# Three gathers between two experts' adds and lots of 107 rows in the expert stages of a hybrid block

**Profile.** How to read it: one execution, slowest core, us unless ns; L and a number is a source line. 1 busy time by engine, 2 the same in 40 slices (tenths; PEclk the granted TensorE clock), 3 DMA queues, 4 the chain that set the end, 5 groups by cost and what they waited for, 6 DMA issues and landing times. The chain is left out here.

```text
span 2156.0 us, 28342 instructions
## 1 busy us (share of the span) xinstructions
PE 1763.3 (82%) x11008; PEld 911.5 (42%) x11008; DVE 1420.4 (66%) x2181; ACT 1264.3 (59%) x1083; POOL 294.8 (14%) x269
## 2 busy tenths in 40 slices
PE   4899989899988898898999956599279999467980
PEld 3444434343423333333334334345058888344430
DVE  3687887878877888788878767522166675593220
ACT  3569879788899898898989823144032111132430
POOL 0000000000000000000000011376300000114762
PEclk9899999999999999999999987788589999777885
DMA  7343425234233343343334359377631211683877
GB/s 269 118 159 127 177 79 186 89 123 181 103 113 132 108 135 133 119 152 116 143 134 142 118 172 291 96 150 128 99 128 59 79 59 40 213 248 108 149 112 197
DMA packets 164068, 295.42 MB, mean 137 GB/s; under 512 B 14432, under 2 KB 76256, under 8 KB 154336
## 3 DMA queue, kind: packets, MB, share of 16 engines
q1 hardware_dynamic: 143968, 249.57, 33.9%
q0 software_dynamic: 19968, 44.05, 11.4%
HBM read 187.14 MB, written 113.77 MB: 140 GB/s over the span
## 5 line engine op out<-in xcount | busy, mean ns | idle before, releaser
L519 ACT ACTIVATE aa_probs<-aa_ps_scores 128x2048 f32<-128x2048 f32 (+1 forms) x320 | 519.8, 1624 | 155.0 <-PE aa_ps_scores L804 148.7
L525 ACT ACTIVATE aa_probs<-aa_probs 128x2048 f32<-128x2048 f32 (+1 forms) x320 | 527.8, 1650 | 0.0
L663 DVE TENSOR_TENSOR aa_total<-aa_total,aa_probs 128x2048 f32<-128x2048 f32 (+3 forms) x256 | 487.5, 1904 | 58.4 <-ACT aa_probs L525 50.3
L800 PE MATMUL aa_ps_scores<-aa_qk 32*128 32x512 f32 (+3 forms) x2560 | 329.8, 585 | 74.7 <-ACT aa_probs L519 74.2
L822 PE MATMUL aa_ps_context<-aa_probs,aa_v 128*32 128x512 f32 (+3 forms) x2560 | 301.5, 543 | 11.3 <-DVE aa_probs L644 11.3
L800 PEld LDWEIGHTS aa_ps_scores<-aa_qk 32*128 32x128 f32 x2560 | 101.6, 186 | 236.5 <-ACT aa_probs L519 175.6
L1037 POOL DMA_INDIRECT x<-f_res,f_row_of x96 | 141.6, 1475 | 68.4 <-DMA x<-f_res,f_row_of 39.9
L1344 PE MATMUL f_ps_result<-f_w,f_hid 64*112 64x512 f32 x192 | 107.5, 684 | 27.9 <-ACT f_res L1099 27.9
L822 PEld LDWEIGHTS aa_ps_context<-aa_probs,aa_v 128*32 128x32 f32 x2560 | 50.7, 108 | 187.2 <-issue 131.5
L735 PE MATMUL aa_ps_shared<-aa_xT_hi,aa_w_hi 128*128 128x512 f32 x256 | 116.8, 456 | 8.9 <-DVE aa_xT_lo L600 7.0
L1229 DVE SCALAR_TENSOR_TENSOR f_z<-f_ps_hidden,f_up 64x448 f32<-64x448 f32 x24 | 14.8, 616 | 164.2 <-ACT f_up L1088 164.2
(11 more groups left out here) (196 smaller groups left out, 2719.0 us busy)
## 6 DMA issues: line engine op xcount, KB each, us to landing
aa_xT_hi<-turned_rows_hi SPq DMA_DIRECT2D x28, 1024.0 KB, 4.8
aa_xT_lo<-turned_rows_lo SPq DMA_DIRECT2D x28, 1024.0 KB, 7.0
aa_rows<-in_x SPq DMA_DIRECT2D x64, 256.0 KB, 3.0
f_x_in<-x SPq DMA_DIRECT2D x16, 1024.0 KB, 8.4
xn<-f_xn SPq DMA_DIRECT2D x16, 1024.0 KB, 6.8
turned_rows_hi<-aa_xT_hi SPq DMA_DIRECT2D x8, 1024.0 KB, 4.4
turned_rows_lo<-aa_xT_lo SPq DMA_DIRECT2D x8, 1024.0 KB, 7.9
values<-aa_v_out SPq DMA_DIRECT2D x32, 256.0 KB, 2.3
```

What stands on the lines that cost most here:

```text
L519: nc.scalar.activation(probs[:, u % RP, :, left:], ps_s[:, :, left:], ACT.Tanh, scale=1.0 / (SQRT_HD * CAPPED)).then_inc(tanh_done, 1)
L525: nc.scalar.activation(at, at, ACT.Exp, scale=CAPPED).then_inc(exp_done, 1)
L663: nc.vector.tensor_tensor(acc[:, :, left:], before[:, :, left:], probs[:, u % RP, :, left:], ALU.add).then_inc(summed, 1)
L800: nc.tensor.matmul(ps_s[:, h, left:], qk[rows_h, 1, keys], qk[rows_h, 0, queries], start=True, stop=False)
```

**Timings so far.**

| what | value |
|---|---|
| median of 3 runs | 2160.02 us (2157.84 to 2163.38) |
| time of the profiled execution | 2157.77 us |
| its span | 2156.0 us |
| mean granted TensorE clock | 0.907 |
| PE busy | 1763.3 us (82%) |
| DVE busy | 1420.4 us (66%) |
| ACT busy | 1264.3 us (59%) |
| POOL busy | 294.8 us (14%) |
| adds to x (L1037, POOL) | x96, 1475 ns each |
| gathers (L1026, POOL) | x96, 950 ns each |

**Reference program.**

```python
def _L0_ffn_ref(hidden_states, gate_w, w1, w2, w3):     # E = 12 experts, F = 64
    cap = math.ceil(T / E * CAP_FACTOR)                 # ceil(4096 / 12 * 1.25) = 427
    probs = softmax(x @ gate_w.T)
    rw, sel = top_k(probs, 2);  rw = rw / rw.sum(-1)
    def per_expert(e, we1, we2, we3):
        # the first cap (token, choice) pairs of expert e, in order
        xs = x[tok]
        h = silu(xs @ we1.T * (xs @ we3.T)) @ we2.T
        w = where(valid, rw[tok, slot], 0.0)
        return (tok, h * w[:, None])
    out = zeros((T, H)).at[toks.ravel()].add(contribs)

x = x + attn_a(layernorm(x))
x = x + ffn(layernorm(x))
x = x + attn_b(layernorm(x))
x = x + ffn(layernorm(x))
```

**Modification.** The slots of an expert, at least 427, are cut into four lots of 107 instead of 112, so that `SPARE` is 428 instead of 448; every tile, matmul, transpose and DMA that has one of these sizes follows, the spare rows with them. GpSimd still issues the gathers of six experts ahead of the first adds. The 24 gathers that are left are issued three at a time after the adds of an expert, for the first eight experts, instead of four at a time ahead of them, for the first six behind the first.

```diff
 ST = 4
-TS = 112
+TS = -(-CAP // ST)
 SPARE = ST * TS
...
-            def gather(e):
-                if e >= RB:
+            def gather(e, j):
+                if e >= RB and j == 0:
                     pool.wait_ge(rows_turned, (e - RB + 1) * C)
-                for j in range(ST):
-                    nc.gpsimd.indirect_dma_start(
-                        rows[:, e % RB, j, :], None, xn_d,
-                        bass.IndirectOffsetOnAxis(row_of[:, j, e:e + 1], 0)).then_inc(gathered[e % RB], 16)
+                nc.gpsimd.indirect_dma_start(
+                    rows[:, e % RB, j, :], None, xn_d,
+                    bass.IndirectOffsetOnAxis(row_of[:, j, e:e + 1], 0)).then_inc(gathered[e % RB], 16)
...
-            for e in range(RB + 2):
-                gather(e)
+            for e in range(RB + 3):
+                for j in range(ST):
+                    gather(e, j)
+            between = [(e, j) for e in range(RB + 3, E_N) for j in range(ST)]
             for e in range(E_N):
-                if e + RB + 2 < E_N:
-                    gather(e + RB + 2)
                 scatter(e)
+                for f, j in between[3 * e:3 * e + 3]:
+                    gather(f, j)
             pool.wait_ge(scattered, E_N * ST * 16)
```

**Forecast.** GpSimd's queue was taken to set the pace in the expert stages. From 2160 us, minus 11 for gather order and narrower tiles, plus 95 for clearing stores on one engine, gives 2244 us, range 2143 to 2305 us.

**After the run.** The edit cost 46.1% of the run time.

The changed kernel takes 3154.35 us (median, 3146.22 to 3158.34) against 2158.93 us (2153.17 to 2163.38): ratio 1.4608, 95% interval 1.4562 to 1.4654. It is 995 us slower.

The account below looks back on a forecast made before the run.

Parts of the forecast that it names:

- The clearing stores: Expert stages: two spare-row stores on one engine delay the x load; 45 to 50 us a stage, about 95 us.
- the discount: Expert stages: some of the clearing stores' 60 us comes back in later steps, so 45 to 50 us a stage stay.
- The indirect transfers: Gathers and adds in the expert stages: if split like the clearing stores, time far above the range; no size given.
- The order of the gathers: GpSimd in expert stages: three gathers, 3.8 us, fill the 4.01 us wait for adds; some 7 us gained a stage.
- both brakes: Expert stages: compute side takes 12.57 us for some experts and last gathers come later; part of the gain is lost.
- The narrower tiles: Tiles of 107 rows in the expert stages: about 1 us gained a stage.

**Why the prediction was wrong.**

**The main cause.** A DMA of 107 rows is carried by one DMA engine instead of 16. This holds for the two stores that clear the spare rows in each expert stage, and for every gather and add of an expert's rows; the gathers and adds account for about 870 of the 995 us. 107 is prime and 112 is 7 x 16. With lots of 112 rows and the new order of gathers the kernel took 2167 us, with 108 rows 2179 us, with 111 rows 2445 us and with 107 rows 3154 us. These sizes leave 7, 9, 37 and 107 rows to an engine, if the number of engines is the largest divisor up to 16 of the rows: 16, 12, 3 and 1. Two of the counts are seen directly: behind the clearing stores the DMA share was 0.07 at 26 GB/s with 107 rows (one engine) and 0.20 at 77 GB/s with 111 (three), and while a single add of 107 rows was in flight it was 0.07 as well. That the count for 108 rows is 12 is inferred from its times and packets. The Trainium skill, "DMA: Bandwidth & Descriptors", section "Why a DMA increments its semaphore by 16 and not by 1", states this rule and gives 127 partitions as a case of a single engine. The traces agree, for the stores and for the indirect transfers. The exception that it names is for some direct copies issued by GpSimd; the gathers and adds here are indirect, and they follow the rule.

**The clearing stores: cause right, size too small.** The prediction foresaw that the two stores would sit on one engine ahead of the next x load and delay that load by about 60 us (landing at about 1357 us in place of 1298 us). It took 45 to 50 us a stage for the loss, since some of the delay would come back in the later steps. The load had landed at 1361.8 us, against 1297.6 us in the kernel before. From the first x load of the stage to this landing the way grew by 61.5 us, and from the first x load to the first gather by 61.6 us: nothing came back. In the second stage the first gather was 59.6 us later. With the clearing stores alone given 112 partitions again the kernel fell from 3154 to 3029 us. So the 60 us were right and the discount was the slip, 10 to 15 us a stage.

**The indirect transfers: the step that failed.** The prediction named, in one sentence, that gathers and adds might be split in the same way, and said that the time would then be far above its range. It gave this neither a price nor a chance of its own: its sum, 2244 us, holds no loss but that of the clearing stores, and its range ends at 2305 us. This was the dearest part: about 868 us remain when the clearing stores are mended (3029 against 2161 us), the few us of the new order of gathers among them. It could have been priced from the trace of before. While GpSimd issued only adds there, the DMA share (the last figure but one in the window below) was 0.66 and an expert took about 10.7 us, so 448 rows used 0.66 x 16 x 10.7 = 113 us of engine time, 0.25 us a row:

```profile
1495.00:1506.00 11.00, 10.31 (x37) 4.92 (x36) 2.64 (x4) 4.32 (x8) 6.12 (x5) 0.97 0.66 83
```

On one engine an add of 107 rows is then 27 us. The fourth add of an expert was issued 5.4 us after the first, so an expert was bound to take some 32 us in place of 11 to 12, and 24 experts about 500 us more; this is an estimate from the figures of the kernel before. In the changed kernel the last of four adds had landed 26.0 us after its issue. The rest is in GpSimd's own time: issuing an add took 4.15 us in place of 1.46 us, which put the fourth 13.3 us behind the first and gave the 39.4 us measured behind the last gathers, and experts with gathers took about 45 us, with 18 us of standstill in them. That part could not be read from the kernel before. A risk that multiplies a transfer by 16 needs its price before its chance.

**The order of the gathers: wrong sign.** The prediction held that GpSimd's queue sets the pace, and that three gathers of 1.27 us fill its wait of 4 us for landing adds, with 8 to 14 us to gain in the two stages together, the narrower tiles included. With lots of 112 rows and the new order alone the kernel took 2167.07 us against 2160.75 us, ratio 1.0041 (1.0023 to 1.0059), so it lost 6 to 9 us. The arithmetic on GpSimd was right, since its wait for landings fell from 39.9 to 21.2 us; but the wait for scaled results rose from 4.1 to 32.0 us. In the first stage of the kernel before, TensorE delivered an expert every 11.74 us and was busy for 11.31 of 12 us. That is close behind GpSimd's 12.17 us and slower than the 10.9 us that the new order aims at. The prediction noticed 12.57 us for some experts only. The gathers that now come later made TensorE wait 2 to 5 us for rows near the end. The prediction saw both brakes and took them for a part of the gain, where they took all of it.

**The narrower tiles** were put at about 1 us a stage; nothing in these runs separates them from the rest. Nor did a kernel run with lots of 107 rows and the old order of gathers, so it is not shown whether the two changes together cost more than each by itself.

**What to carry to other kernels.**

Before a partition count or row count is changed, ask how many of 16 engines can share it evenly, for every DMA that has this size, whether SyncE or GpSimd issues it: fewer rows can cost far more than padding. Five padding rows in 112 are 4% of the bytes; leaving them out took 15 of 16 engines away. A wait on an issuing queue is only worth filling if the engines that feed it are faster than the new pace, and if the work moved into the gap is not needed earlier.

**What the runs showed of the hardware that was not expected.**

The time that GpSimd spends to issue an indirect DMA grows with the rows that one engine gets, though the rows in all hardly change. The packets of its queue grow too. (The row for 112 is of the kernel before; all times are medians.)

| rows (per engine, by the divisor rule) | gather, median us | add, median us | gather lands, us | add lands, us | packets per DMA |
|---|---|---|---|---|---|
| 112 (7) | 0.937 | 1.464 | 3.5 | 4.8 | 104 |
| 108 (9) | 1.002 | 1.572 | 3.9 | 5.5 | 128 |
| 111 (37) | 1.374 | 2.285 | 7.7 | 9.3 | 464 |
| 107 (107) | 2.285 | 4.150 | 10.4 | 13.0 | 1304 |

The last column is the packets of GpSimd's queue over its 192 DMAs (19968, 24576, 89088 and 250368). It is 12 x (rows per engine) + 20 in all four, which also supports 12 engines for 108 rows. The bytes stay at 42.5 to 44.2 MB, so the extra packets are all but empty. What they are the runs do not show. The landing times are what the profile infers for each DMA, while all adds count on one semaphore. With 107 rows they range from 11.6 to 26.4 us for the adds, and GpSimd's wait for a whole set of four ended 26 us after the last was issued, twice the median.

The queues themselves stand still while a single engine has many rows before it. With 107 rows GpSimd does so for 17 to 20 us between two gathers and for 19.6 us between two late adds, with no semaphore to wait for, and SyncE's queue for 32.9 and 34.4 us at two issues. With 111 rows there is no such standstill between gathers, and one of 9.4 us between two late adds of the first stage. A later DMA on the same queue waits too, as the load of x did. By what limit a queue stops, and why only there, the runs do not show. TensorE's granted clock fell with the idle time: in the window from 1313 to 1347 us, where it did nothing, it stood at 0.50 (1.2 of 2.4 GHz), and over the whole span it was 0.777 against 0.907 before.
